# Routed experts with down matmuls beside gate and up, earlier weight loads, and copies ahead of exponentials

**Profile.** The page is one execution under the profiler, slowest core; times in us unless marked ns, Lnnn a source line. Parts: engine busy times, 40 slices in busy tenths (PEclk is TensorE's granted clock), DMA queues, the critical chain, the costliest instruction groups (busy, mean ns, idle before and its releaser), DMA issues. The chain is left out here.

```text
span 7239.9 us, 73744 instructions
## 1 busy us (share of the span) xinstructions
PE 5510.7 (76%) x25118; PEld 3301.1 (46%) x25118; DVE 3642.3 (50%) x5886; ACT 2190.5 (30%) x3174; POOL 981.7 (14%) x736
## 2 busy tenths in 40 slices
PE   6777777699877257746968778877787787769769
PEld 3333332266545133333646666666653233335545
DVE  5665568611334767954545565555545555551112
ACT  3544468522162121012222222222213544331101
POOL 2011000000100123423211111111101100121001
PEclk8999989899898589968979999999998999889889
DMA  0000000000000000000000000000000000000220
GB/s 33 7 7 3 5 5 0 12 18 17 20 5 8 21 15 13 0 11 31 0 6 5 5 5 4 5 5 5 5 12 12 4 4 4 7 21 26 102 90 18
DMA packets 72572, 104.17 MB, mean 14 GB/s; under 512 B 13542, under 2 KB 56122, under 8 KB 71544
## 3 DMA queue, kind: packets, MB, share of 16 engines
q1 hardware_dynamic: 69240, 96.68, 4.1%
q0 software_dynamic: 3072, 4.25, 0.2%
HBM read 93.51 MB, written 11.53 MB: 15 GB/s over the span
## 5 line engine op out<-in xcount | busy, mean ns | idle before, releaser
L658 DVE TENSOR_REDUCE l3x_s_negmax<-l3x_s_ps 128x1 f32<-128x1024 f32 x256 | 304.3, 1219 | 130.5 <-PE l3x_s_ps L463 130.4
L1064 PE MATMUL l0x_rho<-l0x_z,l0x_sel 128*77 128x512 f32 x616 | 303.5, 617 | 75.6 <-DVE l0x_z L1028 70.6
L658 DVE TENSOR_REDUCE l0a_negmax<-l0a_ps 128x1 f32<-128x1024 f32 x256 | 304.1, 1218 | 88.9 <-PE l0a_ps L463 87.5
L999 ACT ACTIVATE l0x_h<-l0x_feT,l0x_txb 128x1024 f32 x308 | 331.3, 1139 | 20.8 <-DVE l0x_z L1028 18.8
L628 ACT ACTIVATE l3x_s_pt<-l3x_s_ps 128x1024 f32<-128x1024 f32 x256 | 247.2, 1023 | 130.6 <-PE l3x_s_ps L523 130.1
L2677 PE MATMUL l3a_p_ps<-l3a_wsb,xT 128*128 128x512 f32 x512 | 243.7, 640 | 49.2 <-issue 41.2
L463 PE MATMUL l0a_ps<-l0a_part,l0a_qm 128*128 128x512 bf16 x512 | 169.9, 416 | 130.4 <-DVE l0a_negmax L658 77.4
L1382 DVE SCALAR_TENSOR_TENSOR x_res<-l0f_e_ps,l0f_wgt,x_res 128x256 f32<-128x256 f32 x128 | 61.9, 483 | 389.1 <-PE l0f_e_ps L1342 389.1
L463 PE MATMUL l3x_s_ps<-l3x_s_part,l3x_s_qm 128*128 128x512 bf16 x512 | 168.0, 412 | 114.2 <-DVE l3x_s_negmax L658 62.5
L1330 PE MATMUL l0f_e_ps<-xT,l0f_e_w 128*128 128x512 f32 x512 | 226.9, 598 | 10.5 <-DMA l0f_e_b<-in_l0f_b 10.5
L1342 PE MATMUL l0f_e_ps<-l0f_e_w,l0f_e_hT 128*128 128x256 f32 x1024 | 225.6, 379 | 0.0
(11 more groups left out here) (800 smaller groups left out, 12096.3 us busy)
## 6 DMA issues: line engine op xcount, KB each, us to landing
l0f_e_w<-in_l0f_W SPq DMA_DIRECT2D x16, 512.0 KB, 4.4
l3f_e_w<-in_l3f_g SPq DMA_DIRECT2D x8, 1024.0 KB, 6.1
l3f_e_w<-in_l3f_u SPq DMA_DIRECT2D x8, 1024.0 KB, 8.1
l3f_e_w<-in_l3f_d SPq DMA_DIRECT2D x8, 1024.0 KB, 11.1
l3a_wsb<-in_l3a_w SPq DMA_DIRECT2D x9, 512.0 KB, 3.4
l0a_w<-in_l0a_wqk SPq DMA_DIRECT2D x8, 512.0 KB, 3.3
x_res<-in_x SPq DMA_DIRECT2D x1, 2048.0 KB, 8.4
l1a_qkw_cs<-in_l1a_cs SPq DMA_DIRECT2D x2, 1024.0 KB, 8.1
```

The costliest lines, as they stand in the source:

```text
L658: dve.tensor_reduce(negmax[:, m // HC, m % HC, :], ps[:, bank:bank + 2, :], AX.XY, ALU.max, negate=True).then_inc(s["mx_done"], 1)
L999: last = act.activation(h[:, t % 2, k, :], feT[:, k, bass.ds(bi * S, S)], ACT.Tanh, bias=txb[:, k, bass.ds(bi * S2 + t, 1)])
L1064: last = pe.matmul(rho[0:S2, hf, :], sel[:, S2 - 1 - t:2 * S2 - 1 - t], z[:, t % 2, hf * 512:(hf + 1) * 512], start=(t == 0), stop=(t == S ...
```

**Starting point.**

- time, median of 3 runs: 7237.83 us (7233.55 to 7242.99)
- profiled execution: its own time / span: 7241.67 us / 7239.9 us
- TensorE, VectorE, ScalarE, GpSimd busy: 5510.7, 3642.3, 2190.5, 981.7 us
- `l3f_ln`, transposes; `l3f_rms`, transposes: 6459.02, 5.59 us; 6475.58, 5.84 us
- `l3f_s`, first matmul, TensorE idle before it: 6525.01, 22.90 us, ended by the load of the down weights
- `l3f_e`, gate and up / down matmuls: 152.7 us / 56.7 + 29.3 us
- `l3f_t`, gate and up / down matmuls: 113.2 us / 55.7 us
- layer 2 cross attention, first and last exponential: 3191.6 and 3352.5 us (32 of them)
- layer 3 cross attention, first and last exponential: 6295.9 and 6394.2 us (32 of them)

**Computes.**

```
xn = xf * rsqrt(mean(xf * xf) + eps)              # xf: the 2048 tokens
probs = softmax(xn @ router_w.T)                  # 8 experts
topk_p, topk_i = top_k(probs, 2);  rw = topk_p / sum(topk_p)
xg = xf[dispatch]                                 # 8 experts x 320 rows (capacity)
gate = silu(einsum('ech,ehi->eci', xg, rg))       # inner size 1024
up   = einsum('ech,ehi->eci', xg, ru)
eout = einsum('eci,eih->ech', gate * up, rd)
routed = scatter_add(eout * weight * valid)
shared = silu(x @ sg) * (x @ su) @ sd             # inner size 2048, all tokens
return shared + routed
```

**Change tried.** Routed experts: TensorE now does gate and up of expert e, the transposes of the rows of e+1, and down of expert e. The hidden rows have one slot in place of two, and each down matmul of the first group waits for its own part of them. The loads are cut in two: gate and up of expert e+2 start when the gate and up matmuls of e are done, the down weights when its down matmuls are. The weights of the first shared half are loaded during the layer norm, those of expert 0 during the RMS norm, and those of the second shared half and of expert 1 at the beginning of the routed stage. For that, three weight slots live through the whole part, and the router's input lies in the tile that later receives the results. In the cross attention helper, ScalarE issues the copy of unit u - LAG ahead of the exponential of unit u.

```diff
-def experts(c, name, srcT, wgt, n_experts, inner, w1, w2, gate=None, b1=None, square=False, beside=None, more=None):
+def experts(c, name, srcT, wgt, n_experts, inner, w1, w2, gate=None, b1=None, square=False, beside=None, more=None, held=None):
...
-        w1_sb = st.sb("w1", [P, 2, G, KC, inner])
-        w2_sb = st.sb("w2", [P, 2, MI, D])
+        w1_sb, w2_sb = held or (st.sb("w1", [P, 2, G, KC, inner]), st.sb("w2", [P, 2, MI, D]))
...
-                        if n == 0:
+                        if n == 0 and held is None:
                             pe.wait_ge(s[f"w_in{j}"], (i + 1) * (16 * loads))
...
             def _(sp):
-                for e in range(E + 1):
-                    j = e % 2
-                    if e < E:
-                        if e >= 2:
-                            sp.wait_ge(s["xg"], e - 1)
-                        load_weights(sp, pieces(rows_in, xr, e, j), s[f"x_in{j}"])
-                        if e >= 2:
-                            sp.wait_ge(s["down"], e - 1)
-                        load_weights(sp, [(w1[:, j, 0], w_gate[e].rearrange("(k p) m -> p k m", p=P)),
-                                          (w1[:, j, 1], w_up[e].rearrange("(k p) m -> p k m", p=P)),
-                                          (w2[:, j], w_down[e].rearrange("(k p) m -> p k m", p=P))], s[f"w_in{j}"])
-                    if e >= 1:
-                        sp.wait_ge(s["er"], e)
-                        for sb, row in pieces(rows_out, er, e - 1, 1 - j):
-                            sp.dma_start(row, sb).then_inc(s[f"stored{1 - j}"], 16)
...
+                bring_rows(0)
+                bring_rows(1)
+                bring_up(1)
+                bring_down(1)
+                load_weights(sp, later, s["later_in"])
+                for e in range(E):
+                    if e + 2 < E:
+                        sp.wait_ge(s["xg"], e + 1)
+                        bring_rows(e + 2)
+                        sp.wait_ge(s["up"], (e + 1) * MI)
+                        bring_up(e + 2)
+                        sp.wait_ge(s["down"], e + 1)
+                        bring_down(e + 2)
+                    sp.wait_ge(s["er"], e + 1)
+                    for sb, row in pieces(rows_out, er, e, e % 2):
+                        sp.dma_start(row, sb).then_inc(s[f"stored{e % 2}"], 16)
...
-                    pe.wait_ge(s["h"], (e + 1) * MI)
+                        pe.wait_ge(s[f"down_in{j}"], (e + 1) // 2 * 16)
                     for q in range(SC):
                         for m in range(MI):
-                            last = pe.matmul(ps[0:CW[q], 6 + q // 2, (q % 2) * D:(q % 2 + 1) * D], hT[:, j, m, q * P:q * P + CW[q]],
-                                             w2[:, j, m, :], start=(m == 0), stop=(m == MI - 1))
+                            if q == 0:
+                                pe.wait_ge(s["h"], e * MI + m + 1)
+                            last = pe.matmul(ps[0:CW[q], 6 + q // 2, (q % 2) * D:(q % 2 + 1) * D], hT[:, m, q * P:q * P + CW[q]],
+                                             w2[j][:, 0, m, :], start=(m == 0), stop=(m == MI - 1))
                     last.then_inc(s["down"], 1)
...
                 turn(0)
-                up(0)
-                for e in range(1, E + 1):
-                    if e < E:
-                        turn(e)
-                        up(e)
-                    down(e - 1)
+                for e in range(E):
+                    up(e)
+                    if e + 1 < E:
+                        turn(e + 1)
+                    down(e)
...
                 for u in range(U + 2 * QT + 2):
+                    if LAG <= u < U + LAG:
+                        copy(u - LAG)
                     if u < U:
                         act.wait_ge(s["shift"], u + 1)
                         if u >= EB:
                             act.wait_ge(s["turned"], u - EB + 1)
                         act.activation(ex[:, u % EB, 0:W], sc[:, u % 3].rearrange("p h n -> p (h n)"), ACT.Exp,
                                        scale=DH ** -0.5).then_inc(s["exp"], 1)
-                    if LAG <= u < U + LAG:
-                        copy(u - LAG)
...
+            norm_transpose(c, "l3f_ln", c.x, dst_tok=feat, dst_T=c.xT, ahead=weights(1, *shared(0)))
+            rT = got[:, 0].rearrange("p t d -> p (t d)").rearrange("p (k n) -> p k n", k=KC)
+            norm_transpose(c, "l3f_rms", feat, dst_T=rT, eps=float(np.finfo(np.float32).eps), rms=True,
+                           ahead=weights(0, d["l3f_g"][0], d["l3f_u"][0], d["l3f_d"][0]))
...
+            experts(c, "l3f_s", c.xT, one, 1, half, None, None, gate=True, beside=send, held=(w1[1], w2[1]))
...
+        dispatched_experts(c, "l3f_e", rows_in, rows_out, got, half, d["l3f_g"], d["l3f_u"], d["l3f_d"], w1[0:2], w2[0:2],
+                           weights(2, *shared(1)))
+        experts(c, "l3f_t", c.xT, one, 1, half, None, None, gate=True, beside=fetch, more=combine, held=(w1[2], w2[2]))
```

More of the change, by code:

```diff
@@ L1297, in experts, with _ @@
         with nc.Block() as block:
-            @block.sync
-            def _(sp):
-                for e in range(n_experts):
-                    j = e % 2
[L1303 to L1310, removed]
+            if held is None:
+                @block.sync
+                def _(sp):
+                    for e in range(n_experts):
+                        j = e % 2
+                        sp.wait_ge(s[f"w_free{j}"], e // 2)
+                        for g, ww in enumerate([w1] if gate is None else [gate, w1]):
+                            sp.dma_start(w1_sb[:, j, g], ww[e].rearrange("(k p) m -> p k m", p=P)).then_inc(s[f"w_in{j}"], 16)
+                        sp.dma_start(w2_sb[:, j], w2[e].rearrange("(k p) m -> p k m", p=P)).then_inc(s[f"w_in{j}"], 16)
+                        if b1 is not None:
+                            sp.dma_start(b_sb[:, j], b1[e]).then_inc(s[f"w_in{j}"], 16)
+                    for j in range(J):
+                        sp.wait_ge(s[f"w_in{j}"], n_experts // J * 16 * loads)
             if beside is not None:
@@ L1399, in _, with dispatched_experts @@
                             add_out(u - 1)
-def dispatched_experts(c, name, rows_in, rows_out, got, inner, w_gate, w_up, w_down):
+def dispatched_experts(c, name, rows_in, rows_out, got, inner, w_gate, w_up, w_down, w1, w2, later):
     nc = c.nc
@@ L1416, in dispatched_experts @@
         xg = st.sb("xg", [P, 2, KC, C])
-        hT = st.sb("hT", [P, 2, MI, C])
+        hT = st.sb("hT", [P, MI, C])
         gated = st.sb("gated", [P, 2, C])
-        w1 = st.sb("w1", [P, 2, 2, KC, inner])
-        w2 = st.sb("w2", [P, 2, MI, D])
         er = st.sb("er", [P, 2, SC, D])
         ps = st.ps("ps", [P, 8, 512])
-        names = ("w_in0", "w_in1", "x_in0", "x_in1", "turned", "xg", "up", "sil", "h", "down", "er", "stored0", "stored1")
+        names = ("up_in0", "up_in1", "down_in0", "down_in1", "later_in", "x_in0", "x_in1", "turned", "xg", "up", "sil", "h", "down", "er", "stored0", "stored1")
         s = {n: st.sem(n) for n in names}
@@ L1437, in _, with bring_rows, bring_up, bring_down @@
             def _(sp):
-                for e in range(E + 1):
-                    j = e % 2
-                    if e < E:
-                        if e >= 2:
-                            sp.wait_ge(s["xg"], e - 1)
-                        load_weights(sp, pieces(rows_in, xr, e, j), s[f"x_in{j}"])
-                        if e >= 2:
-                            sp.wait_ge(s["down"], e - 1)
-                        load_weights(sp, [(w1[:, j, 0], w_gate[e].rearrange("(k p) m -> p k m", p=P)),
-                                          (w1[:, j, 1], w_up[e].rearrange("(k p) m -> p k m", p=P)),
-                                          (w2[:, j], w_down[e].rearrange("(k p) m -> p k m", p=P))], s[f"w_in{j}"])
-                    if e >= 1:
-                        sp.wait_ge(s["er"], e)
-                        for sb, row in pieces(rows_out, er, e - 1, 1 - j):
-                            sp.dma_start(row, sb).then_inc(s[f"stored{1 - j}"], 16)
+                def bring_rows(e):
+                    load_weights(sp, pieces(rows_in, xr, e, e % 2), s[f"x_in{e % 2}"])
+                def bring_up(e):
+                    load_weights(sp, [(w1[e % 2][:, 0, 0], w_gate[e].rearrange("(k p) m -> p k m", p=P)),
+                                      (w1[e % 2][:, 0, 1], w_up[e].rearrange("(k p) m -> p k m", p=P))], s[f"up_in{e % 2}"])
+                def bring_down(e):
+                    load_weights(sp, [(w2[e % 2][:, 0], w_down[e].rearrange("(k p) m -> p k m", p=P))], s[f"down_in{e % 2}"])
+                bring_rows(0)
[14 more added lines that the diff above has]
+                        sp.dma_start(row, sb).then_inc(s[f"stored{e % 2}"], 16)
+                sp.wait_ge(s["later_in"], 16 * len(later))
                 for j in range(2):
@@ L1473, in up @@
                     j = e % 2
-                    pe.wait_ge(s[f"w_in{j}"], (e // 2 + 1) * 48)
```

(49 more changed lines are left out.)

**Effect.** New time over old: 0.9712, so faster.

The kernel after takes 7030.07 us (median of four runs, 7019.02 to 7035.52) beside 7236.1 us before: a ratio of 0.9712, 95% interval 0.9695 to 0.9729, or 208 us less at the profiled spans (7239.9 and 7031.9 us). The forecast was 7058 us, 180 us less, with a range of 7030 to 7095: the measured time lies at its lower edge.

The account below looks back on a forecast made before the run. It took TensorE's waits on loads to bound the routed experts and ScalarE's order the cross attention. Savings of 127 + 45 + 8 = 180 us turn 7237.8 into about 7058 us, range 7030 to 7095.

Parts of the forecast that it names:

- The forecast of 96 us for this: Routed experts: ending TensorE's wait for rows and weights between experts takes 16 us from each of six experts, 96 us.
- the pause minus the transposes plus the slow matmuls after it: Routed experts, per expert: 14.8 us pause, less about 1 us for transposes, plus 2.2 us of slow clock, 16 us.
- the load's price at the head of the stages: Two shared halves of the last feed-forward part: they no longer begin with a load, 11.6 us saved each.
- 8 us for the first expert: First routed expert: about 8 us saved, an estimate from a 7.84 us wait.
- the claim that the two norms hide the loads put into them: Layer norm and RMS norm: at about 17 us each, they hide the weight loads moved into them.
- 127 were forecast: Routed experts, first expert and two shared halves together: 127 us saved.
- The rival: Routed experts: TensorE without pauses held at half clock, their 239 us doubling, about 7297 us; chance of slower 0.02.
- The step that failed: Cross attention with the copy first on ScalarE: about 45 us saved in layer 2, some 8 us in layer 3.
- The mechanism: Cross attention: the dependency loop from scores to scores spans two units; with the copy ahead of the exponential, three.
- one pair of units, 11.0 us: Layer 2 cross attention: two units take 11.0 us; a unit falls from 5.1 to about 3.6 us, over 32 units.
- room for VectorE: Layer 3 cross attention: at 3.1 us a unit and near VectorE's own work, only some 8 us are saved.

**Why the forecast had the causes right and the gain too small.**

The main cause of the measured gain is that TensorE no longer waits between routed experts: 331.5 us from the first gate matmul to the last down matmul became 231.7. Before, an expert's weights were asked for only when the down matmuls of the expert two earlier had freed the slot, and the gate matmuls were next in line: the rows and the weights together left TensorE about 14 us idle on each of six experts (49.9 us on weights and 32.9 us on rows). With the old order of matmuls and loads released slot by slot the stretch took 238.6 us, with the new order and one late release 231.5 us; so the load's time between its issue and its use is what counts, and the new order and the split release are two ways to get it. In all three kernels the rows, too, are asked for earlier, ahead of a store that they stood behind before; that was not tried alone. The kernel had two slots before. The Trainium skill, "Trainium Kernel Development and Optimization", section Best Practices, advises to double-buffer so that loads overlap compute. This case's trace shows that two slots alone do not do it: TensorE waited 58.4 us for the weights with two slots, and not at all with two slots and an earlier request.

The forecast of 96 us for this, worked out as the pause minus the transposes plus the slow matmuls after it, on six experts, was right: 99.8 us. Its terms were right too: the pauses were 15.3 us in the mean where 14.8 were taken, and the matmuls after them 1.9 us slower where 2.2 were taken. So was the load's price at the head of the stages, 11.6 us for each shared half (13.4 and 12.2) and 8 us for the first expert (8.7), and so was the claim that the two norms hide the loads put into them (the transposes of the two start 16.56 us apart before and 16.49 us apart after). These add up to 134 us where 127 were forecast. The early loads at the heads of the stages were not run alone; their share is read from the traces before and after.

The rival, that a TensorE without pauses would be held at half its clock, did not happen: through the routed experts the granted clock was 0.86 before, with the pauses, and 0.99 after, without them.

The step that failed is the size of the gain in the cross attention, 45 us in layer 2 and 8 us in layer 3; with the order on ScalarE changed alone the two stages gave 61.0 and 13.0 us. The mechanism was the forecast's: an exponential that waits for GpSimd stood ahead of a copy that was ready, TensorE's next transposes waited for the copy, the next scores for them, and so the loop advanced two units a turn; with the copy first it advances three. A second copy after each one, 0.8 us more, lengthened layer 2 by 15.5 us in the old order (half of 0.8 us on 31 units is 12) and by 7.6 us in the new one (a third is 8); in layer 3 by 10.9 and 1.1 us. ScalarE was busy for 26% of the stage in layer 2; a low busy share says nothing of a link in a loop.

The size was off for two reasons. First, the forecast measured the two sides of the subtraction differently. It took one pair of units, 11.0 us, for the length of the loop and divided it by three, 3.6 us a unit, but set against it 5.1 us a unit, about the mean of the stage. That pair was slower than the mean, 2 x 5.19 = 10.4 us. With the mean on both sides a unit goes from 5.19 to 10.4 / 3 = 3.46 us, which is 54 us on 31 units in place of 45.

Both stood behind a wait, of 4.39 and 3.85 us, so one wait does not tell the level; the stage as a whole showed that there was something to gain. In the new order TensorE is busy for 78% of the stage in place of 59%, the clock is 0.93, and the links themselves are shorter. The Trainium skill, "TensorE: Matmul & The Clock Gate", section "Part 1: The HAM clock gate", says that the engine is throttled by default and that activity releases it. This case's trace agrees, with 0.78 beside 0.93 for the same matmuls. With the old order and five extra matmuls in every second pause, so with more work, the clock was 0.92 and the stage 157.8 us in place of 169.6. The units then came every (3333.7 - 3186.1) / 31 = 4.76 us; two thirds of that is 3.17, and 3.30 was measured with the new order. So, with the clock raised first, about 12 of the 61.6 us are the clock's and about 50 the loop's. Taken the other way round, the loop at the low clock gives the 54 us worked out above, an estimate, and some 8 are left for the clock: the split depends on the order, the sum does not.

In layer 3 the forecast left room for VectorE, which by its share is what binds there: it is busy for 70.72 of 75 us in the new order. The stage gave 13 us in place of 8, a small miss in the same direction; how much of it is due to the clock, which went from 0.94 to 0.98, was not tried.

**What to carry to other kernels.**

Count for every load the time from its issue to its first use, not the number of slots; when that is shorter than the load takes, either release the slot earlier or move work in between; here one of the two was enough. Look also at what stands ahead of the load on its queue. In a pipeline over several engines look for the instruction that waits while another, behind it on the same engine, is ready: its swap changes how many units a loop spans, and the gain is the loop's length by the old and the new count. Take that length from the mean of the whole stage, on both sides, and price TensorE's links at the clock that they will have once the pauses are gone. Where the trace names one engine for a wait, and another's instruction ends just as it ends, count which of the two the program waits for.

**What the runs showed of the hardware that was not expected.**

Extra work on TensorE made a stage shorter: 160 extra matmul records, 326 ns each at the median, put into its pauses took 11.8 us off a stage of 169.6 us, while the granted clock rose from 0.78 to 0.92. The opposite came too: with a longer link on ScalarE TensorE's clock was 0.73 in place of 0.78, and the stage took 15.5 us more where the link's own share is 12; that the clock took the other 3 us was not tested alone.
